# Matmuls that nobody reads, in and behind the last waits of three cross-attentions

**Profiler page.** How to read it: one execution, slowest core, us unless ns; L and a number is a source line. 1 busy time by engine, 2 the same in 40 slices (tenths; PEclk the granted TensorE clock), 3 DMA queues, 4 the chain that set the end, 5 groups by cost and what they waited for, 6 DMA issues and landing times.

```text
span 731.1 us, 8532 instructions
## 1 busy us (share of the span) xinstructions
PE 568.5 (78%) x3237; PEld 377.4 (52%) x3238; DVE 458.5 (63%) x1024; ACT 258.3 (35%) x506; POOL 133.5 (18%) x147
## 2 busy tenths in 40 slices
PE   5984435866689899999697576699869684899868
PEld 3632225644554746666454233477745242577734
DVE  5687687559475364545765599676532699666433
ACT  2242232333234232222252444344432444444431
POOL 3012001121200200000210388300010587000010
PEclk9798565668889689999889779799989989799979
DMA  9200000000000000000500000100000002000000
GB/s 313 95 1 0 1 0 1 0 0 1 0 2 1 0 2 0 1 1 0 215 1 1 0 0 14 31 1 2 1 0 1 0 0 45 1 2 1 1 0 29
DMA packets 11657, 13.99 MB, mean 19 GB/s; under 512 B 8155, under 2 KB 9265, under 8 KB 11106
## 3 DMA queue, kind: packets, MB, share of 16 engines
q1 hardware_dynamic: 11618, 13.47, 5.7%
HBM read 11.34 MB, written 0.52 MB: 16 GB/s over the span
## 4 chain that ended last, share of the span: by engine, by line
PE 56%; DVE 34%; ACT 4%; issue 3%; POOL 2%; DMA 1%; POOLq 0%; DVEq 0%; SPq 0%; ACTq 0%
DVE rotBbuf L1604 5%; PE bank L1213 4%; PE bank L1420 4%; PE bank L1222 4%; PE bank L552 4%; PE bank L1224 4%; PE bank L1682 3%; PE bank L1472 3%; PE bank L510 3%; PE bank L1450 2%; PE bank L583 2%; DVE ss L1579 2%; PE bank L1467 2%; PE bank L562 2%; DVE stats L339 2%
## 5 line engine op out<-in xcount | busy, mean ns | idle before, releaser
L371 POOL TENSOR_TENSOR rstd<-veps,neg_half 128x4 f32<-128x4 f32 x20 | 20.9, 1044 | 417.0 <-DVE veps L344 417.0
L1373 PE MATMUL bank<-late_buf,yT 128*128 128x512 f32 x96 | 54.4, 711 | 10.7 <-DVE qnbuf L1591 7.7
L1623 DVE TENSOR_REDUCE mx<-bank 128x2 f32<-128x384 f32 x64 | 32.7, 552 | 44.5 <-PE bank L1420 44.3
L1344 POOL TENSOR_TENSOR rotAbuf<-qnbuf,wdT_buf 128x512 f32<-128x512 f32 x32 | 53.1, 1679 | 22.6 <-DVE qnbuf L1591 15.8
L1295 DVE SCALAR_TENSOR_TENSOR big<-bank,w_mb,big 128x512 f32<-128x512 f32 x32 | 24.0, 751 | 35.8 <-ACT big L1243 35.8
L1394 PE MATMUL bank<-w_keys,rotAbuf 128*128 128x128 f32 x128 | 22.4, 327 | 27.9 <-DVE rotAbuf L1613 27.9
L1243 ACT ACTIVATE big<-bank,w_mb 128x512 f32<-128x512 f32 x32 | 22.0, 687 | 59.8 <-PE bank L1224 59.8
L658 DVE TENSOR_REDUCE qnbuf<-bank 128x8 f32<-128x616 f32 (+1 forms) x36 | 35.4, 1012 | 10.8 <-PE bank L510 10.4
L1604 DVE TENSOR_TENSOR rotBbuf<-qnbuf,wtmp 128x512 f32<-128x512 f32 x32 | 39.9, 1289 | 0.2
L1394 PEld LDWEIGHTS bank<-w_keys,rotAbuf 128*128 128x128 f32 x128 | 17.0, 166 | 42.6 <-DVE rotAbuf L1613 41.8
L1556 ACT ACTIVATE sS<-bank 128x512 f32<-128x512 f32 x32 | 19.1, 597 | 53.8 <-PE bank L1454 44.0
(11 more groups left out here) (288 smaller groups left out, 1279.9 us busy)
## 6 DMA issues: line engine op xcount, KB each, us to landing
late_buf<-in_mL SPq DMA_DIRECT2D x3, 1024.0 KB
big<-big SPq DMA_DIRECT2D x8, 195.0 KB, 3.5
late_buf<-in_lLqkv SPq DMA_DIRECT2D x1, 1536.0 KB, 6.6
w_keys<-in_keys SPq DMA_DIRECT2D x1, 979.5 KB
w_query<-in_query SPq DMA_DIRECT2D x1, 768.0 KB, 7.2
late_buf<-in_lLw SPq DMA_DIRECT2D x1, 682.0 KB, 8.6
X<-in_x SPq DMA_DIRECT2D x2, 256.0 KB, 5.1
late_buf<-in_lLwo SPq DMA_DIRECT2D x1, 512.0 KB, 7.5
```

The costliest lines, as they stand in the source:

```text
L1344: gp.tensor_tensor(rotA[b][:, a, :, :], qn[b][:, a, :, :], tabC[:, t, a:a + 1, :].to_broadcast([P, LH, LD]), ALU.mult)\
L1373: ins = te.matmul(bank[b][j][:, :], yT[b][:, t * P:(t + 1) * P], W["lLqkv"][:, l, j * LHD:(j + 1) * LHD], start=True, stop=True)
L1623: ins = v.tensor_reduce(mx[b][:, 2 * i:2 * i + 2], bank[b][i][:, 0:2 * SPAN].rearrange("p (h k) -> p h k", k=SPAN), AX.X, ALU.max)
```

**Starting point.**

| what | before |
|---|---|
| time, median of 3 runs | 734.03 us (733.6 to 734.6) |
| the profiled execution: its time, its span | 733.08 us, 731.1 us |
| mean granted clock of TensorE | 0.853 of full speed |
| busy: TensorE, VectorE, ScalarE, GpSimd | 568.5, 458.5, 258.3, 133.5 us |
| `project(1)` of stages 0, 4, 6 starts at | 72.39, 240.61, 397.77 us |
| it takes | 3.78, 3.59, 3.68 us |
| TensorE's wait before `turn_back(1, 1)` in stage 0 | 7.56 us |
| TensorE from `project(1)` of stage 0 to its next matmul | 7.42 us |
| granted clock 70.0 to 88.0 us | 0.50 in every stretch read |
| granted clock 250.0 to 260.0 us | 0.50 in every stretch read |

**Computes.**

```python
q = _split_heads(query @ Wq.T + bq)
k = _split_heads(key @ Wk.T + bk)
v = _split_heads(value @ Wv.T + bv)
scores = jnp.einsum('bhqd,bhkd->bhqk', q, k)
scores = scores * tau[:, :, None, None] + delta[:, None, None, :]
scores = scores / jnp.sqrt(jnp.asarray(DK, scores.dtype))
p_attn = jax.nn.softmax(scores, axis=-1)
x = jnp.einsum('bhqk,bhkd->bhqd', p_attn, v)
...
return x @ Wo.T + bo
...
x = x + _L0_xcond_ref(_layernorm(x, axis=-1), ctx_1024, ...)
x = x + _L0_ffn_ref(_layernorm(x, axis=-1), ...)      # quantised weights
...
x = x + _L2_xcond_ref(_layernorm(x, axis=-1), ctx_1024, ...)
x = x + _L2_ffn_ref(_layernorm(x, axis=-1), ...)      # mixture of experts
x = x + _L3_xcond_ref(_layernorm(x, axis=-1), ctx_1024, ...)
x = x + _L3_ffn_ref(_layernorm(x, axis=-1), ...)      # local attention, GLU
```

**Change tried.** A helper issues matmuls that multiply a tile of ones by 384 columns of the query weights into a bank of PSUM from which nobody reads their product. Each is 128x128 by 128x384 in fp32. They stand in every cross-attention: four between `turn_out(1, 1)` and `turn_back(1, 1)`, three between that and `project(1)`, ten behind it. TensorE works in the order of its program, so what stands behind them waits for them.

```diff
+            def keep_busy(n):
+
+                for _ in range(n):
+                    te.matmul(bank[0][0][:, 0:NX * P], ones_sq[:, :], W["a_wq"][:, :, 0:P], start=True, stop=True)
+
             for t in range(NT):
                 scores_first(t)
             turn_max(0, 0)
...
             values(1, 8, 9, 10, 11)
             turn_back(1, 0)
             turn_out(1, 1)
+            keep_busy(4)
             turn_back(1, 1)
+            keep_busy(3)
             project(1)
+            keep_busy(10)
```

**Predicted.** Each attention's last batch half was taken as a serial chain with TensorE waiting and its clock halved at the projection. Third attention -3.5, second 0, first +0.9 us: sum -2.6, 731.4 us; range 728.0 to 735.6 us.

**After the run.** Change in run time: +0.83%.

| what | before | after |
|---|---|---|
| time, median | 734.09 us (733.6 to 734.6, 4 runs) | 740.42 us (739.5 to 741.93, 4 runs) |
| ratio to before, 95% interval | | 1.0083 (1.0061 to 1.0104) |
| the profiled execution: its time, its span | 733.08, 731.1 us | 739.5, 737.5 us |
| mean granted clock of TensorE | 0.853 | 0.877 |
| busy: TensorE, VectorE, ScalarE, GpSimd | 568.5, 458.5, 258.3, 133.5 us | 591.7, 457.5, 258.2, 134.0 us |

What follows compares the result with a forecast made beforehand.

Steps and rivals of the forecast that it cites:

- The price of an added matmul: All added matmuls of 384 columns: an estimated 0.32 us each at full clock, 0.64 us at half.
- That the second attention pays for the ten with nothing to hide them: Behind the second attention's projection: no wait follows, so the ten delay the next key and value matmuls by 3.2 us.
- That the filled waits keep the clock up over the projections of the second and third attention: Last-half projections there: full clock instead of half, 1.9 us shorter on the path; 1.6 us net in the second attention.
- the four and the three ahead of a projection: Four (1.3 us) fit a 1.38 us wait; three (1.0 us) overrun a 0.69 us wait by 0.3 us.
- That keys and values behind the ten run partly at full clock: Stretch after the second attention's ten, at half clock before: partly at full clock, an estimated -1.6 us.
- Third attention, -3.5 us: Projection 1.9 us shorter for 0.3 us; ten hide in 3.96 us wait; about 2 us more won, partly in local attention.
- First attention, +0.9 us: Clock stays half; three cost 1.9 us in a 0.7 us wait, +1.2 us; ten hide; quantised stage returns 0.3 us.
- The prediction's strongest way to slower: Clock falls before projections anyway; each attention pays 1.2 us, the second 3.2 us more: about 741 us; slower had chance 0.22.

**Why the prediction was wrong.**

The kernel took 740.42 us against 734.09 before; the prediction was 731.4. The main cause first. Behind the second attention's projection TensorE has no wait: the next stage's key matmuls are ready at once, and behind them come the transposes that the experts' stage waits for. The ten added matmuls stand on that path and take 6.45 us, and the whole span grew by 6.4. With these ten alone the kernel took 740.33 us (1.0077 of before, 1.0048 to 1.0105); with everything but these ten it took 734.81 us (0.9996, 0.9973 to 1.0018).

**The price of an added matmul was mis-sized by two; this is the step that failed.** The prediction took 0.32 us for 384 columns, from two weight loads 0.43 us apart, read as the distance of two matmuls of 512 columns. They are the two instructions of one fp32 matmul. The trace of before, and the prediction's own row of the projection, showed it: a projection of eight matmuls in the program stands there as x16. The trace of after has ten added ones as `PE bank L590 x20` in 6.45 us, 0.645 us each. The Trainium skill, page "FP8 and Floating Point Precision", section "TensorE Precision Notes", says that true fp32 takes four passes through the array. Four passes of 384 columns at 2.4 GHz are 0.64 us, an estimate from that page with which the trace agrees. With matmuls of half the width, which do cost what was forecast (3.25 us for ten), the kernel took 730.32 us (725.47 to 734.40). That this is near the forecast 731.4 is in part luck: in its trace the first attention is 0.1 us shorter than before (forecast: 0.9 longer), the second 0.1 (forecast: even) and the third 2.1 (forecast: 3.5), and about 2 us of the 4.3 us gain stand where nothing was changed.

**That the second attention pays for the ten with nothing to hide them** was foreseen, at 3.2 us; it was 6.45.

**That the filled waits keep the clock up over the projections of the second and third attention** was right: 1.8 us in the chain instead of 3.6. But the prediction let the four and the three ahead of a projection cost 0.3 us net of the waits. They are an estimated 4.5 us of work (7 times 0.645) in waits of 2.1 us, and in the second attention they start the projection 2.2 us later, more than the 1.8 us that it gains. So this half of the change is worth nothing: with the four and the three alone the time was 735.38 us (1.0010, 0.9991 to 1.0029). At half width they are 2.2 us, the stretch from `project(0)` to the end of `project(1)` is 1.5 us shorter than before (8.95 against 10.47), and the forecast was 1.6.

**That keys and values behind the ten run partly at full clock**, for 1.6 us, failed in the changed kernel (7.50 against 7.63 us, and 7.25 with the ten alone) and came in with half the width (5.84 us, 1.8 less). In the changed kernel and in that of half the width they begin at full clock; in one it falls some 3.5 us after the last added matmul, in the other 5.8 us after it, when they are done. What sets that was not tried, and each figure is of one traced execution. Half the width without the ten behind the second attention was not run either: by these parts (8.95 us, and 7.6 to 7.8 us for keys and values without the ten) the stretch would be an estimated 16.6 to 16.7 us there against 18.0 with them.

**Third attention, -3.5 us:** it was +0.3 us, from `project(0)` to VectorE's second sum of squares behind it (25.71 against 25.43 us). The ten take 6.45 us where the wait was 3.96, so the first transposes come late. The full clock pays that back: all eight transposes run in one go, and the first four instructions of the local attention's projections take 2.00 us against 3.19. At half width the same stretch was 23.35 us: -2.1 us, of which 1.6 is won by the end of the projection.

**First attention, +0.9 us:** it was +0.1, from the turn back to the table load of the next stage (17.18 against 17.11 us). The prediction had the clock at half from the turn back through the projection, in spite of the four matmuls at the start of the wait. Windows of the changed kernel (stretch, its length, busy us of PE, PEld, DVE, ACT, POOL, granted clock, DMA):

```profile
65.00:70.00 5.00, 0.13 (x1) 0.00 (x0) 4.90 (x7) 0.00 (x0) 3.78 (x4) 0.98 0.00 0
70.00:74.00 4.00, 3.90 (x10) 2.62 (x11) 0.04 (x1) 0.60 (x1) 0.68 (x1) 0.60 0.02 4
74.00:76.00 2.00, 2.00 (x18) 1.98 (x17) 0.00 (x0) 0.00 (x0) 0.00 (x0) 1.00 0.00 0
```

The four delayed the fall (0.98 over 65 to 70 us against 0.68 before), but as forecast the clock was at half at the turn back, which took 1.12 us against 1.13. The three added matmuls behind it took 2.96 us, the forecast 1.9. What failed is the step after: the clock rose while they ran, and the projection took 1.80 us instead of 3.79. The three ate that gain, and behind the projection the chain of VectorE sets the pace.

The prediction's strongest way to slower had a like figure, 741 us, for another reason, and its nearness is luck: it had the clock at half over the projections in spite of the added matmuls. In the changed kernel it was at 1.00 over all three. The range of 728.0 to 735.6 us missed 740.42 because it gave the price of an added matmul no room: at full clock, 3.2 us more behind the second attention and 2.2 us more of work ahead of each projection.

**What to carry to other kernels.**

Before pricing an added instruction, count its kind in the trace against the program: x16 for eight matmuls says that each is two instructions, and the distance between two rows is then half the price. Work without a reader that holds TensorE's clock gained here only as far as it was shorter than the wait that it filled plus what the clock gave back; look at what stands next in the engine's own program. Ten such matmuls with no wait behind them cost 6.45 us on the path. The same change with half the columns was 4.3 us faster than the kernel before, of which the traces place a little over 2 us in the changed stretches.

**What the runs showed of the hardware.**

- The clock fell under an engine that never stopped. At the second attention's end of the kernel before, TensorE is busy without a gap, yet the clock is at 0.96 of full over 244.2 to 247.9 us and at 0.50 over each stretch read from there to 260 us. What the engine did before the fall: key and value matmuls of 77 to 128 columns. Counted from the start of `project(0)`, it came at 13.9 us before and at 14.0 us in both kernels without the ten there, whether or not the waits ahead of the projection were filled. The ten matmuls of 384 columns (6.45 us) moved it to 20.8 us in both kernels that have them; half as wide (3.25 us) they moved it to 18.0 us. These times are worked out from the mean granted clock of short stretches around each fall.
- One kernel's runs differ, and in some kernels the clock goes with it. The ten runs with only the ten matmuls of the second attention went from 736.76 us at a mean granted clock of 0.858 to 744.33 us at 0.841; the unchanged kernel spread from 732.39 us at 0.855 to 737.30 us at 0.842. It is not so in every kernel: in that with everything but those ten, 732.36 us came with 0.876 and 735.90 us with 0.877. In single traces, one of each, the path from the third attention's second sum of squares to the end, where nothing was changed, took 314.8 us before and 312.0 us in the kernel with half the width. The Trainium skill, page "TensorE: Matmul & The Clock Gate", section "Part 1: The HAM clock gate", has the gate's windows run free of the kernel, so that the number of slow matmuls varies between runs of the same kernel. The runs here agree in so far as the mean granted clock of one kernel varied (0.841 to 0.858 over the ten runs above); that the cause is where the windows lie, no run here shows.
